# Top-2 gates: first-layer weights loaded a stage earlier and centred first, second-layer weights split in pieces, exponential later, first gates and biases loaded in the gates stage

## The edit

The raw first-layer weights get a tile of their own that lives from the retention stage on; their DMA is the last that retention issues, and the tile later serves as the buffers `hs` of the layers. In the gates stage they are centred ahead of the router's weights, each piece of 512 columns in a PSUM tile of its own, and ScalarE rounds one piece after each of the groups 1 to 4. The second-layer weights are rounded in four pieces after the groups 5 to 8, and VectorE, not GpSimd, subtracts. A chunk's exponential comes two groups later in ScalarE's list. GpSimd clears only the diagonal of `beats`. The biases, and the gates of the layers' first tile, are loaded in the gates stage, and a Gelu on one column follows the last exponential. Increments of a semaphore that nothing waits on are gone.

```diff
+TILES = [320] + [512] * 15 + [320]
...
-                    token_statistics(nc, st, g * G, G).then_inc(s["stats_made"], 1)
+                    token_statistics(nc, st, g * G, G)
...
+                sp.dma_start(st["raw_w1"][:].rearrange("d (e h) -> d e h", e=E1), io["W1"].rearrange("e d h -> d e h")).then_inc(st["raw_w1_in"], 16)
+                sp.wait_ge(st["raw_w1_in"], 16)
...
+    W1_AT, W2_AT = range(1, 1 + NW), range(5, 5 + NW)
...
-        p_w = [m.ps(f"m_pw{i}", [D, 512]) for i in range(2)]
+        p_w = [m.ps(f"m_pw{i}", [D, 512]) for i in range(NW)]
...
-        p_c = [m.ps(f"m_pc{i}", [MOST, E1 // 2, S]) for i in range(2)]
+        p_c = [p_w[2 + i][0:MOST, 0:E1 // 2 * S].rearrange("b (e s) -> b e s", s=S) for i in range(2)]
+        warm = m.sb("m_warm", [S, 1])
...
-                sp.dma_start(w1f[:], io["W1"].rearrange("e d h -> d e h")).then_inc(w1_in, 16)
                 sp.dma_start(w2f[:], io["W2"].rearrange("e (c p) d -> p (e c) d", p=D)).then_inc(w2_in, 16)
+                sp.dma_start(st["n_b1"][:], io["b1m_t"]).then_inc(st["biases_in"], 16)
+                for j in range(3):
+                    sp.dma_start(st["n_b2"][j * E1:(j + 1) * E1, :], io["b2m"]).then_inc(st["biases_in"], 16)
                 for k in range(len(CHUNKS)):
+                    if k == 1:
+                        sp.wait_ge(gates_out[0], 16)
+                        rows, n = gates.rearrange("e b s -> e (b s)"), TILES[0]
+                        for i in range(E1 // 2):
+                            sp.dma_start(st["n_gate"][i][:, :, 0:n], rows[2 * i:2 * i + 2, 0:n].unsqueeze(0).broadcast_to([D, 2, n])).then_inc(st["gate_in"][i], 16)
+                        for j in range(3):
+                            sp.dma_start(st["n_ct0"][j * E1:(j + 1) * E1, 0:n], rows[:, 0:n]).then_inc(st["gate_in"][1], 16)
...
-                nc.gpsimd.memset(beats[:], 0.0).then_inc(made_by_pool, 1)
+                nc.gpsimd.memset(beats[:].rearrange("s m a b -> s m (a b)")[:, :, ::E1 + 1], 0.0).then_inc(made_by_pool, 1)
...
-                pool.wait_ge(w_kept, NW + 2)
-                nc.gpsimd.tensor_tensor(w2[1][:], w2f[:], w2[0][:], ALU.subtract)
...
+                def low_w2(i):
+                    dve.wait_ge(w2_high, i + 1)
+                    c = slice(i * 512, (i + 1) * 512)
+                    nc.vector.tensor_tensor(w2_flat[1][:, c], w2f_flat[:, c], w2_flat[0][:, c], ALU.subtract)
...
                 for i in range(NW):
                     low_w1(i)
+                for i in range(NW):
+                    low_w2(i)
...
-                act.wait_ge(w_centred, 1)
-                nc.scalar.copy(wrc[:], bc(p_w[0][:, 0:E1], 1, WIDE // E1)).then_inc(w_kept, 1)
-                for i in range(NW):
-                    act.wait_ge(w_centred, i + 2)
-                    nc.scalar.copy(w1_flat[0][:, i * 512:(i + 1) * 512], p_w[i % 2][:]).then_inc(w_kept, 1)
+                act.wait_ge(w_centred, NW + 1)
+                nc.scalar.copy(wrc[:], bc(p_x[1][:, 0:E1], 1, WIDE // E1)).then_inc(w_kept, 1)
                 for g in range(NG + 4):
...
-                    if g == 4:
-                        act.wait_ge(w2_in, 16)
-                        nc.scalar.copy(w2[0][:], w2f[:]).then_inc(w_kept, 1)
+                    if g in W1_AT:
+                        high_w1(g - W1_AT[0])
+                    if g in W2_AT:
+                        high_w2(g - W2_AT[0])
                     for k in range(len(CHUNKS) - 1):
-                        if g == ENDS[k] // G + 1:
+                        if g == ENDS[k] // G + 3:
                             exponent(k)
...
                 exponent(len(CHUNKS) - 1)
+                nc.scalar.activation(warm[:], st["minus_half"][:, 0:1], ACT.Gelu)
                 keep_gates(len(CHUNKS) - 1)
...
                 pe.wait_ge(cmat_made, 1)
+                pe.wait_ge(st["raw_w1_in"], 16)
+                for i in range(NW):
+                    nc.tensor.matmul(p_w[i][:], cmat[:], w1f_flat[:, i * 512:(i + 1) * 512], start=True, stop=True).then_inc(w_centred, 1)
                 pe.wait_ge(gate_in, 32)
-                nc.tensor.matmul(p_w[0][:, 0:E1], cmat[:], wr[:], start=True, stop=True).then_inc(w_centred, 1)
-                pe.wait_ge(w1_in, 16)
-                pe.wait_ge(w_kept, 1)
-                for i in range(NW):
-                    wait(pe, w1_low, i - 1)
-                    nc.tensor.matmul(p_w[i % 2][:], cmat[:], w1f_flat[:, i * 512:(i + 1) * 512], start=True, stop=True).then_inc(w_centred, 1)
+                nc.tensor.matmul(p_x[1][:, 0:E1], cmat[:], wr[:], start=True, stop=True).then_inc(w_centred, 1)
...
-        hs = [m.sb(f"n_hs{i}", [D, WT]) for i in range(HS)]
+        hs = [st["raw_w1"][:, i * WT:(i + 1) * WT] for i in range(HS)]
...
-                for t in range(NT):
+                for t in range(1, NT):
                     for k in range(PB):
                         load(t, k)
...
+        st = dict(st, raw_w1=m.sb("raw_w1", [D, E1 * H1]), raw_w1_in=m.sem("raw_w1_in"))
         retention(nc, io, st)
```

More of the change, by code:

```diff
@@ L125, in patch_tokens @@
         tok_made = m.sem("tok_made")
-        turned, h_made, stats_made = m.sem("tok_turned"), m.sem("h_made"), m.sem("tok_stats_made")
+        turned, h_made = m.sem("tok_turned"), m.sem("h_made")
         NT = B // TI
@@ L230, in statistics @@
                     dve.wait_ge(h_made, g + 1)
-                    token_statistics(nc, st, g * TI, TI).then_inc(stats_made, 1)
+                    token_statistics(nc, st, g * TI, TI)
                 for u in range(NU):
@@ L357, in attention @@
         probs_ready, probs_turned, pt_ready = m.sem("a_probs_ready"), m.sem("a_probs_turned"), m.sem("a_pt_ready")
-        mixed, added, stats_made = m.sem("a_mixed"), m.sem("a_added"), m.sem("a_stats_made")
+        mixed, added = m.sem("a_mixed"), m.sem("a_added")
         with nc.Block() as block:
@@ L402, in statistics @@
                     dve.wait_ge(added, g + 1)
-                    token_statistics(nc, st, g * G, G).then_inc(stats_made, 1)
+                    token_statistics(nc, st, g * G, G)
                 ticks_written_out(NG, [(3, row_max), (4, add), (0, norm), (3, invert), (4, statistics), (2, v_bias), (1, place)])
@@ L928, in retention @@
                 "scored", "maxed", "shifted", "exped", "cls_gathered", "halved", "summed", "totalled", "tot_squared", "p_turned", "pt_kept", "mixed", "squared", "y_kept",
-                "squares_added", "ve_ready", "root_steps", "yh_ready", "y_turned", "u1_ready", "u_ready", "out_made", "added", "stats_made")
+                "squares_added", "ve_ready", "root_steps", "yh_ready", "y_turned", "u1_ready", "u_ready", "out_made", "added")
         s = {n: m.sem("t_" + n) for n in sems}
@@ L1365, in top2_gates @@
         cmat = m.sb("m_cmat", [D, D])
-        w1f, w2f = m.sb("m_w1f", [D, E1, H1]), m.sb("m_w2f", [D, NI, D])
+        w1f_flat, w2f = st["raw_w1"], m.sb("m_w2f", [D, NI, D])
         diag = [m.sb(f"m_diag{i}", [S, PART, S]) for i in range(PARTS)]
@@ L1371, in top2_gates @@
         gt = [m.sb(f"m_gt{i}", [MOST, 2, E1 // 2, S]) for i in range(2)]
-        p_w = [m.ps(f"m_pw{i}", [D, 512]) for i in range(2)]
+        p_w = [m.ps(f"m_pw{i}", [D, 512]) for i in range(NW)]
         p_x = [m.ps(f"m_px{i}", [D, W]) for i in range(2)]
         p_l = [m.ps(f"m_pl{i}", [S, G, WIDE]) for i in range(2)]
-        p_c = [m.ps(f"m_pc{i}", [MOST, E1 // 2, S]) for i in range(2)]
+        p_c = [p_w[2 + i][0:MOST, 0:E1 // 2 * S].rearrange("b (e s) -> b e s", s=S) for i in range(2)]
+        warm = m.sb("m_warm", [S, 1])
         ln = ln_statistics(nc, st, m, "m")
-        gate_in, w1_in, w2_in = m.sem("m_gate_in"), m.sem("m_w1_in"), m.sem("m_w2_in")
+        gate_in, w2_in = m.sem("m_gate_in"), m.sem("m_w2_in")
         cmat_made, made_by_pool = m.sem("m_cmat_made"), m.sem("m_made_by_pool")
-        w_centred, w_kept, w1_low = m.sem("m_w_centred"), m.sem("m_w_kept"), m.sem("m_w1_low")
+        w_centred, w_kept, w1_low, w2_high = m.sem("m_w_centred"), m.sem("m_w_kept"), m.sem("m_w1_low"), m.sem("m_w2_high")
         diag_by_dve = m.sem("m_diag_by_dve")
@@ L1389, in top2_gates @@
         c_turned, gt_ready, gates_out = m.sem("m_c_turned"), m.sem("m_gt_ready"), [m.sem(f"m_gates_out{i}") for i in range(2)]
-        w1_flat, w1f_flat = [t[:].rearrange("p e h -> p (e h)") for t in w1], w1f[:].rearrange("p e h -> p (e h)")
+        w1_flat = [t[:].rearrange("p e h -> p (e h)") for t in w1]
+        w2_flat, w2f_flat = [t[:].rearrange("p i d -> p (i d)") for t in w2], w2f[:].rearrange("p i d -> p (i d)")
         def scaled_identity(op, p):
@@ L1408, in _ @@
                     sp.wait_ge(gates_out[p], 16 * len(CHUNKS) // 2)
+                for i in range(E1 // 2):
+                    sp.wait_ge(st["gate_in"][i], 64 if i == 1 else 16)
             @block.gpsimd
             def _(pool):
-                nc.gpsimd.memset(beats[:], 0.0).then_inc(made_by_pool, 1)
```

(48 more changed lines are left out.)

## The computation

```python
h = h + _L1_ffn_ref(_layernorm(h, axis=-1), Wr, br, W1, b1, W2, b2)

def _L1_ffn_ref(x, Wr, br, W1, b1, W2, b2):
    xf = x.reshape(n, d)
    logits = xf @ Wr.T + br
    probs = jax.nn.softmax(logits, axis=-1)
    top2_prob, top2_idx = jax.lax.top_k(probs, 2)
    comb = jnp.zeros((n, e), x.dtype).at[jnp.arange(n)[:, None], top2_idx].add(top2_prob)
    h = jax.nn.gelu(jnp.einsum('nd,edh->enh', xf, W1) + b1[:, None, :], approximate=False)
    o = jnp.einsum('enh,ehd->end', h, W2) + b2[:, None, :]
    y = jnp.einsum('ne,end->nd', comb, o)
    return y.reshape(b, s, d)
```

## Baseline

| what | value |
|---|---|
| median of 3 runs | 1655.11 us (1652.19 to 1657.78) |
| the profiled execution's own time | 1638.5 us |
| its span | 1636.6 us |
| mean granted TensorE clock | 0.911 |
| TensorE matmul busy | 1468.3 us, 90% |
| VectorE busy | 1265.8 us, 77% |
| ScalarE busy | 962.6 us, 59% |
| GpSimd busy | 679.1 us, 41% |

### One profiled run, no edit

The page is one execution under the profiler, slowest core; times in us unless marked ns, Lnnn a source line. Parts: engine busy times, 40 slices in busy tenths (PEclk is TensorE's granted clock), DMA queues, the critical chain, the costliest instruction groups (busy, mean ns, idle before and its releaser), DMA issues. The chain is left out here.

```text
span 1636.6 us, 28368 instructions
## 1 busy us (share of the span) xinstructions
PE 1468.3 (90%) x9777; PEld 1174.9 (72%) x9777; DVE 1265.8 (77%) x2442; ACT 962.6 (59%) x1890; POOL 679.1 (41%) x774
## 2 busy tenths in 40 slices
PE   6999996887698997899898989887797999999998
PEld 5777775777688467566676667665696877787777
DVE  6988877887676268588887888886476888888886
ACT  5666753555132332566565666563326888888887
POOL 0000000111477001255665566556324777777775
PEclk9999997999565898699998999997767999999999
DMA  9888950000334000000000000000104444544452
GB/s 360 328 333 340 346 212 8 1 2 2 80 104 107 26 1 20 1 2 2 2 2 1 1 2 1 2 2 1 52 3 104 103 103 98 108 101 97 98 108 51
DMA packets 69963, 135.52 MB, mean 83 GB/s; under 512 B 27501, under 2 KB 40390, under 8 KB 63550
## 3 DMA queue, kind: packets, MB, share of 16 engines
q1 hardware_dynamic: 69822, 133.71, 27.6%
HBM read 124.87 MB, written 8.82 MB: 82 GB/s over the span
## 5 line engine op out<-in xcount | busy, mean ns | idle before, releaser
L1651 POOL TENSOR_TENSOR n_hsp<-n_hs,n_hsp 128x512 fp32r<-128x512 f32 (+1 forms) x204 | 277.3, 1362 | 151.6 <-ACT n_hsp L1742 145.2
L1768 PE MATMUL n_ph<-n_xs,n_w 128*128 128x512 f32 (+1 forms) x816 | 231.6, 394 | 6.3 <-DVE n_xs L1661 3.6
L1768 PE MATMUL n_py<-n_hsp,n_w 128*128 128x512 f32 (+1 forms) x816 | 225.1, 384 | 0.7 <-POOL n_hsp L1651 0.6
L1670 DVE TENSOR_TENSOR n_hs<-n_ph,n_gate 128x512 f32<-128x512 f32 (+1 forms) x272 | 176.0, 660 | 63.9 <-ACT n_ph L1736 56.3
L1736 ACT ACTIVATE n_ph<-n_ph,n_b 128x512 f32<-128x512 f32 (+1 forms) x272 | 174.1, 640 | 34.5 <-PE n_ph L1768 33.9
L145 DVE TENSOR_TENSOR tok_xl<-tok_x,tok_xh 128x2560 fp32r<-128x2560 f32 (+2 forms) x80 | 171.8, 2179 | 23.3 <-ACT tok_xh L139 23.3
L412 POOL TENSOR_TENSOR a_pr<-a_ex,a_inv 65x260 f32<-65x260 f32 x32 | 19.7, 616 | 387.9 <-DVE a_inv L395 387.9
L1742 ACT CAST n_hsp<-n_hs 128x512 fp32r<-128x512 f32 (+1 forms) x272 | 161.9, 595 | 25.8 <-DVE n_hs L1670 24.0
L1768 PEld LDWEIGHTS n_ph<-n_xs,n_w 128*128 128x128 f32 x816 | 149.1, 191 | 38.2 <-DVE n_xs L1661 3.9
L1768 PEld LDWEIGHTS n_py<-n_hsp,n_w 128*128 128x128 f32 x816 | 151.0, 189 | 33.7 <-issue 0.7
L139 ACT CAST tok_xh<-tok_x 128x2560 fp32r<-128x2560 f32 x64 | 134.6, 2126 | 45.8 <-PE p_emb L195 43.6
(11 more groups left out here) (249 smaller groups left out, 3239.5 us busy)
## 6 DMA issues: line engine op xcount, KB each, us to landing
tok_x<-in_patches SPq DMA_DIRECT2D x48, 1280.0 KB, 5.7
n_gate<-gates_by_expert SPq DMA_DIRECT2D x60, 512.0 KB, 4.9
tok_x<-in_patches SPq DMA_DIRECT2D x16, 768.0 KB, 5.2
weighted_rows<-r_woh SPq DMA_DIRECT2D x16, 260.0 KB, 3.5
selt<-weighted_rows SPq DMA_DIRECT2D x16, 260.0 KB, 3.1
out<-n_ho SPq DMA_DIRECT2D x32, 130.0 KB
n_gate<-gates_by_expert SPq DMA_DIRECT2D x8, 320.0 KB, 5.0
r_idxb<-chosen_rows SPq DMA_DIRECT2D x16, 130.0 KB
```

The source lines that it names most:

```text
L1651: nc.gpsimd.tensor_tensor(hsp[n % HB][1][:, c], hs[n % HS][:, c], hsp[n % HB][0][:, c], ALU.subtract).then_inc(low_by_pool, 1)
L1670: nc.vector.tensor_tensor(hs[n % HS][:, c], p_h[n % 4][:, c], gate[e // 2][:, e % 2, c], ALU.mult).then_inc(scaled, 1)
L1768: ins = nc.tensor.matmul(out, w[i], x[j], start=first and i + j == 0, stop=last and i == 1)
```

## Expected

TensorE was taken to bound the gates stage's loop over 32 groups. Terms 5.1 + 2.9 + 10.4 + 3.8 - 2.7 = 19.5 us, less 1.5 us, gave 18 us: 1655 to 1637 us, range 1629 to 1648.

## On the chip

The kernel now needs 1.5% less time.

The kernel after takes 1626.32 us (median of 4 runs, 1619.20 to 1630.81) beside 1653.65 us before (4 runs, 1649.23 to 1657.78). The ratio is 0.9852 with a 95% interval from 0.9807 to 0.9898: 17 to 32 us less. Thirty-two later runs of the kernel before took 1635.92 to 1655.38 us. The two profiled executions differ by 16.0 us, 1636.6 against 1620.6 us of span.

A forecast was written before the change was run, and what follows sets the result against it.

The forecast's parts named there:

- The main cause: Gates stage loop: GpSimd's 4.62 us subtraction holds VectorE, ScalarE and at last TensorE; VectorE pieces in idle time gain 2.9 us.
- A stop of TensorE costs the clock: Gates stage loop, after TensorE's 2.89 us gap: clock stays 1.00 instead of 0.50 over 9.25 groups, gaining 10.4 us.
- strongest rival: Gates stage loop: TensorE, idle beforehand, keeps clock 0.50 throughout; kernel ends near 1668 us; chance of slower 0.03.
- The start of the loop: Gates stage: with first-layer weights in SBUF and four buffers, the loop starts near 1161.7 instead of 1166.80, gaining 5.1 us.
- The first gates and the Gelu table: Layers' start: with gates present and Gelu's table loaded before, first scaling starts near 1240.4 instead of 1244.24, gaining 3.8 us.
- The exponential: Gates stage: coming two groups later, it starts the last chunks' chain up to 2.7 us later, a cost.
- The step that was mis-sized: Behind the gates stage loop: the last chunks' chain starts up to 2.7 us later; no other growth was counted.
- the reserve: Gates stage: 1.5 us taken off the gain for pieces that ScalarE has to fit between its copies.

## Review

### Why the prediction was right about the cause and the gain of the stage, and where it missed

**The main cause.** Most of the gain comes from taking one GpSimd instruction out of the gates stage. Before, GpSimd subtracted 2048 columns in 4.62 us halfway through the loop over the images; a VectorE instruction that started inside it took 4.79 us (0.49 us otherwise), ScalarE's exponential waited for it, TensorE stopped for 2.89 us, and from then on its granted clock was 0.50, 1.2 GHz, to the end of the loop. The caught instruction and the exponential in the trace of the kernel before:

```profile
1196.41 4.79 DVE L1442 TENSOR_TENSOR m_lg<-m_lg,m_br 65x320 f32<-65x320 f32 x1 [2.50 <-ACT m_lg L1482]
...
1202.28 0.47 ACT L1474 ACTIVATE m_ex<-m_lg 65x320 f32<-65x320 f32 x1 [4.60 <-DVE m_lg L1444]
```

After, the same subtraction runs as four VectorE pieces, 0.69 us each for the first two and 2.28 us for the last two together, in time in which VectorE had nothing else, TensorE is busy 44.00 of 44 us and the clock is 1.00 throughout; the loop takes 44.8 instead of 59.2 us. With this subtraction alone put back, the gates stage took 81.8 us instead of 68.1 us, and the kernel 1646.2 us, a ratio of 1.0007 (0.9974 to 1.0040) to the kernel before. With the exponential early in both, putting the subtraction back cost 10.5 us: 76.7 against 66.2 us.

The Trainium skill, page "SBUF — State Buffer", section "SBUF: two separate sides", states that VectorE and GpSimd share one pair of SBUF ports, and that a GpSimd instruction that gets it first holds it to its end while a VectorE instruction with two SBUF inputs waits. By that rule, the traces agree: with the subtraction back, VectorE's two-input instruction ended at 1206.46 us, 0.35 us after GpSimd's at 1206.11.

**A stop of TensorE costs the clock.** The prediction said that the clock falls because of the gap and would stay up without it, and put 2.9 + 10.4 = 13.3 us on both; the loop became 14.4 us shorter. Shown by making a stop in another way: two copies added on ScalarE stopped TensorE for 1.64 us, and the clock was 0.50 from there to the end of the loop; the loop grew by 18.8 us. The prediction's strongest rival, that TensorE, idle ahead of the loop, would run all of it at half clock and end near 1668 us (by its own terms about 1670), did not come: the clock was 0.50 in the first 3 us of the weight products and 1.00 from 1161.5 us on, ahead of the loop.

**The start of the loop.** The prediction took 5.1 us from weights that are in SBUF already, with the loop starting when the diagonal matrices are ready; measured 6.2 us. That the late weights held the loop was right; what sets its start now is another wait than it said. The diagonal matrices are ready 5.7 us into the stage instead of 7.2, and the first image is turned at 6.1 us, when TensorE has done the weight products, on which it works from 0.8 us on. Where these products took 0.9 us longer, in the kernel with two copies added on ScalarE, the loop started 0.9 us later, at 7.0 us. Products and matrices come early in part because VectorE's first two instructions, ahead of them, take 0.6 to 0.7 us instead of 2.2 to 2.3; they last about as long as GpSimd's clearing beside them, 0.67 instead of 2.23 us. No run changed the clearing alone.

**The first gates and the Gelu table.** The prediction took 3.8 us from loading the first tile's gates and Gelu's table in the gates stage, as the first scaling had waited 5.81 us for its gates; measured 4.0 us: it no longer waits for a DMA.

**The exponential.** The prediction counted its later place as a cost of 2.7 us, and as part of the remedy it had only the subtraction. With the exponential early again and all else as after, the stage was 1.9 us shorter (66.2 us), so its later place is a cost of that size. It does not help: with the subtraction back it did not prevent the stop.

**The step that was mis-sized** is the end of the loop. The prediction let VectorE's chain for the last chunks grow by those 2.7 us alone. It grew by 5.6 us, from 11.6 to 17.1 us. With the exponential early it takes 14.6 us at full clock, and 11.5 us when the subtraction is back too and the clock falls: a loop at full clock ends sooner than VectorE does, so that 3.0 us of its work on the last chunks, which the slow loop used to cover, stand alone. To these the prediction gave nothing. The late exponential adds 2.5 us to the 14.6, about what was predicted. The two do not simply add up: with the exponential late and the subtraction back, at half clock, the chain took 16.7 us, only 0.4 us less than after. Against that, the 1.5 us that the prediction set aside for weight pieces between ScalarE's copies were not used: TensorE never stopped for them.

**The sum and the range.** Predicted 19.5 us from the rows, 18 us after the reserve; the two traces show 19.0 us from the stage's start to the first scaling. The medians say 27.3 us, and 1626.3 us is below the lower end of the stated range, 1629 us; the 1655.11 us that it started from, times the measured ratio of 0.9852, are 1630.6 us, inside it. What the prediction left out is the spread of a stage that the change hardly touches: two profiles of the kernel before differ by 12.2 us, nearly all of it in the retention stage at a clock of 0.88 against 0.91. The 32 later runs of the kernel before lie in two groups, 14 at 1635.9 to 1642.4 us (mean 1638.9, mean granted clock 0.909 or more) and 18 at 1649.3 to 1655.4 us (mean 1652.5, 0.905 or less). The four runs of the kernel before in the measured times all lie at 1649 us or above, while the four of the kernel after are two at 1619 to 1622 us and two at 1630 to 1631 us. Group against group the gain is 18.0 and 22.0 us, around the 19.0 us of the traces; the 27 us come from the uneven draw. So most of the distance between the median, 1626.3 us, and the forecast of 1637 us is luck of the draw. That the retention stage makes the groups is seen in the two profiles alone, as the other timed runs have no traces.

### What to carry to other kernels

Price a stop of a steadily busy TensorE by what comes behind it: here 1.64 us of idle time made the loop 18.8 us longer. Look in the rows for a long GpSimd instruction beside a VectorE one that takes as long as it, and cut the work into pieces for time in which the waiting engine is free; a long ScalarE instruction among copies that TensorE waits for did the same harm where another stood right ahead of it, and none where it stood alone. And when a loop gets shorter, ask which chain it had covered: here 3.0 us of VectorE's last chunks came out again.

### What the runs showed of the hardware that was not expected

- A stop of 0.57 us was followed by the fall in two kernels, both with the rounding in one piece: soon behind it the eight matmuls that turn a group took 1.52 and 1.39 us instead of 1.06, the next eight 1.92, and the clock was 0.50 to the end of the loop. Stops of 0.45 and 0.46 us in the kernel before, with the exponential early, and with exponential and subtraction both back left the clock at 1.00, up to the next stop where there was one. The two lengths lie close together and at different places of the loop; whether length or place decides was not tried.
- Once at 0.50, the clock did not come back while TensorE had work without a break: 60.00 of 60 us busy at 0.50 in the loop with the subtraction on GpSimd, the rounding in one piece and the exponential early. In the kernel after, the clock is down behind the loop too, where TensorE has little work (0.50 from 1213 to 1225 us), and 1.00 again in the layers, from 1230 us on.
- A GpSimd instruction that holds VectorE need not look slow itself: the subtraction took 4.53 to 4.64 us in the six traces that have it, while the VectorE instruction beside it was caught for 3.08 to 4.82 us.
